# Mixture-of-experts kernel: GpSimd's gathers written out, with index columns read directly from the lists

### What does this kernel compute?

```python
x = x + ga * attn(layernorm(x) * (1 + ca) + sa)          # a state-space mixer; untouched here
h = layernorm(x) * (1 + cb) + sb                          # 8 x 512 tokens of 256
xf = h.reshape(-1, 256)
sel = sigmoid(xf @ expert_sel.T)                          # 64 experts
sel_val, sel_idx = top_k(sel, 4)
gates = zeros((N, 64)).at[arange(N)[:, None], sel_idx].set(sel_val)
hid = einsum('nd,kde->nke', xf, keys)                     # keys 64 x 256 x 128
out = einsum('nke,kev->nv', relu(hid) * gates[:, :, None], values)
x = x + gb * out
```

### What does the change do?

In `run_blocks` GpSimd's loop is written out over all 192 blocks, and each gather takes its column straight from `token_i`; the index tile, its copies, their waits and the semaphore increment ahead of each gather go. In `combine` the loops of all three engines are written out over the 32 tiles, each gather takes its column from `slot_i`, the index tile and VectorE's copies go, and the ring of gathered tiles grows from four to six. The loops of the other engines in `run_blocks` stay.

```diff
@@ run_blocks @@
-            def copy_index(u, it, turns):
-
-                if not isinstance(it, int) or turns > 0:
-                    for r in range(u, u + 4):
-                        pool.wait_ge(gathered[r], 16 * turns)
-                pool.tensor_copy(index[:, u:u + 4], token_i[:, bass.ds(U * it + u, 4)]).then_inc(index_ready, 1)
-
-            copy_index(0, 0, 0)
-
-            def step(u, it):
-                j = U * it + u
-                if u % 4 == 3:
-                    if u == 3:
-                        copy_index(4, it, it)
-                    else:
-                        copy_index(0, it + 1, it + 1)
-                if u % 4 == 0:
-                    pool.wait_ge(index_ready, 2 * it + u // 4 + 1)
-                ring_free(pool, xT_ready, j, U)
-                pool.sem_inc(index_passed, 1)
-                pool.indirect_dma_start(xg[:, u, :], None, h2_dram,
-                                        bass.IndirectOffsetOnAxis(ap=index[:, u:u + 1], axis=0)).then_inc(gathered[u], 16)
-            run(pool, step, 0)
+            for j in range(NBLK):
+                if j >= U:
+                    pool.wait_ge(xT_ready, j - U + 1)
+                pool.indirect_dma_start(xg[:, j % U, :], None, h2_dram,
+                                        bass.IndirectOffsetOnAxis(ap=token_i[:, j:j + 1], axis=0)).then_inc(gathered[j % U], 16)
@@ combine @@
-                for k in range(TOPK):
-                    if k == 0:
-                        pool.wait_ge(index_ready, TT * b + i + 1)
-                        pool.sem_inc(passed, 1)
-                    pool.indirect_dma_start(yg[:, i, k, :], None, y_dram,
-                                            bass.IndirectOffsetOnAxis(ap=index[:, i, k:k + 1], axis=0)) \
-                        .then_inc(gathered[i][k], 16)
-            tiles(pool, gather)
+            for t in range(NT):
+                for k in range(TOPK):
+                    if t >= RING and k == 0:
+                        pool.wait_ge(acc_step, STEPS * (t - RING) + TOPK)
+                    pool.indirect_dma_start(yg[:, t % RING, k, :], None, y_dram,
+                                            bass.IndirectOffsetOnAxis(ap=slot_i[:, t, k:k + 1], axis=0)) \
+                        .then_inc(gathered[t % RING][k], 16)
```

More of the change, by code:

```diff
@@ L1019, in experts @@
         slot_i = ctx.enter_context(nc.sbuf_tensor("slot_i", [P, NT, TOPK], I32))
-        token_i = ctx.enter_context(nc.sbuf_tensor("token_i", [P, NBLK + 4], I32))
+        token_i = ctx.enter_context(nc.sbuf_tensor("token_i", [P, NBLK], I32))
         expert_row = ctx.enter_context(nc.sbuf_tensor("expert_row", [1, NBLK], I32))
@@ L1219, in _ @@
             link(dve.tensor_tensor(steps_to[:, 0:NBLK], steps_to[:, 1:NBLK + 1], steps_to[:, 0:NBLK], ALU.subtract))
-            dve.memset(token_i[:, NBLK:], 0)
-            link(dve.tensor_scalar(token_i[:, 0:NBLK], steps_to[:, 0:NBLK], 0.5, float(TOK // 2), ALU.mult, ALU.add))
+            link(dve.tensor_scalar(token_i[:, :], steps_to[:, 0:NBLK], 0.5, float(TOK // 2), ALU.mult, ALU.add))
 def run_blocks(nc, psum, ident_f, h2_dram, y_dram, weights_sb, token_i, expert_row, weights_loaded):
@@ L1231, in sem @@
             return ctx.enter_context(nc.semaphore(name))
-        index = sb("index", [P, U], I32)
         xg = sb("xg", [P, U, D], F32)
@@ L1238, in run_blocks @@
         yb = sb("yb", [P, 4, D], F32)
-        index_ready = sem("index_ready")
         xT_ready, xT_copied, w_copied = sem("xT_ready"), sem("xT_copied"), sem("w_copied")
@@ L1244, in run_blocks @@
         stored = [sem(f"stored{r}") for r in range(4)]
-        index_passed = sem("index_passed")
         AT_W, AT_X, AT_HID, AT_Y = 4, 6, 7, 8
@@ L1375, in combine @@
 def combine(nc, x_all, mod_dram, y_dram, gates, slot_i, out_tiles):
+    RING = 6
     with ExitStack() as ctx:
@@ L1384, in combine @@
         gb = sb("gb", [P, BATCH, D], F32)
-        index = sb("slot_index", [P, TT, TOPK], I32)
-        yg = sb("y_gathered", [P, TT, TOPK, D], F32)
+        yg = sb("y_gathered", [P, RING, TOPK, D], F32)
         acc = sb("acc", [P, 2, D], F32)
         res = sb("res", [P, 2, D], F32)
-        gb_loaded, index_ready, passed, step_done, res_ready = (
-            sem(n) for n in ("gb_loaded", "slot_index_ready", "slot_index_passed", "acc_step", "res_ready"))
-        gathered = [[sem(f"y_gathered{i}_{k}") for k in range(TOPK)] for i in range(TT)]
+        gb_loaded, acc_step, res_ready = (sem(n) for n in ("gb_loaded", "acc_step", "res_ready"))
+        gathered = [[sem(f"y_gathered{i}_{k}") for k in range(TOPK)] for i in range(RING)]
         out_stored = [sem(f"out_stored{i}") for i in range(2)]
+        STEPS = TOPK + 1
         block = ctx.enter_context(nc.Block())
[L1395 to L1401, removed]
         @block.sync
@@ L1405, in _ @@
             sp.dma_start(gb[:, :, :], mod_dram[:, 5 * D:6 * D].partition_broadcast(P)).then_inc(gb_loaded, 16)
[L1407 to L1411, removed]
+            for t in range(NT):
+                sp.wait_ge(res_ready, t + 1)
+                sp.dma_start(out_tiles[:, t, :], res[:, t % 2, :]).then_inc(out_stored[t % 2], 16)
             for i in range(2):
@@ L1416, in _ @@
         def _(pool):
-            def gather(i, b):
+            for t in range(NT):
                 for k in range(TOPK):
-                    if k == 0:
-                        pool.wait_ge(index_ready, TT * b + i + 1)
-                        pool.sem_inc(passed, 1)
-                    pool.indirect_dma_start(yg[:, i, k, :], None, y_dram,
-                                            bass.IndirectOffsetOnAxis(ap=index[:, i, k:k + 1], axis=0)) \
-                        .then_inc(gathered[i][k], 16)
@@ L1425, in _ @@
-            tiles(pool, gather)
+                    if t >= RING and k == 0:
[3 more added lines that the diff above has]
+                        .then_inc(gathered[t % RING][k], 16)
         @block.vector
         def _(dve):
-            def set_index(i, b):
-                dve.tensor_copy(index[:, i, :], slot_i[:, bass.ds(TT * b + i, 1), :].rearrange("p a k -> p (a k)")) \
-                    .then_inc(index_ready, 1)
@@ L1433, in add_up @@
-            def add_up(i, b, more):
-                t, steps = TT * b + i, TOPK + 1
-                a = acc[:, i % 2, :]
+            for t in range(NT):
+                a = acc[:, t % 2, :]
                 for k in range(TOPK):
-                    gate = gates[:, bass.ds(t, 1), k:k + 1].rearrange("p a k -> p (a k)")
-                    dve.wait_ge(gathered[i][k], 16 * (b + 1))
+                    dve.wait_ge(gathered[t % RING][k], 16 * (t // RING + 1))
+                    y = yg[:, t % RING, k, :]
@@ L1439, in add_up @@
                     if k == 0:
-                        ins = dve.tensor_scalar(a, yg[:, i, k, :], gate, None, ALU.mult)
+                        dve.tensor_scalar(a, y, gates[:, t, k:k + 1], None, ALU.mult).then_inc(acc_step, 1)
                     else:
[L1442 to L1464, removed]
+                        dve.scalar_tensor_tensor(a, y, gates[:, t, k:k + 1], a, ALU.mult, ALU.add).then_inc(acc_step, 1)
+                    dve.wait_ge(acc_step, STEPS * t + k + 1)
+                if t == 0:
+                    dve.wait_ge(gb_loaded, 16)
@@ L1468 @@
+                dve.tensor_tensor(a, a, gb[:, t // TT, :], ALU.mult).then_inc(acc_step, 1)
+                dve.wait_ge(acc_step, STEPS * t + STEPS)
+                if t >= 2:
+                    dve.wait_ge(out_stored[t % 2], 16 * (t // 2))
+                dve.tensor_tensor(res[:, t % 2, :], a, x_all[:, t, :], ALU.add).then_inc(res_ready, 1)
 def kernel(**inputs):
```

### Where does the old version spend its time?

One profiled execution on the slowest core, in us unless ns is written; L12 is line 12 of the kernel. 1 busy time (PEld: TensorE's weight loads), 2 busy tenths in 40 slices (PEclk: granted clock), 3 DMA queues, 4 the chain that ended last, 5 costly groups with the idle time before them and its releaser, 6 DMA issues. The chain is left out here.

```text
span 1367.9 us, 24815 instructions
## 1 busy us (share of the span) xinstructions
PE 851.5 (62%) x6997; PEld 666.1 (49%) x7044; DVE 933.6 (68%) x1493; ACT 832.9 (61%) x1601; POOL 1012.1 (74%) x812
## 2 busy tenths in 40 slices
PE   5277777877877778777767412479989887600000
PEld 2165666766666567665656310147767674400000
DVE  2388998989989798899898557963333332145555
ACT  3678898897888978979866210467777765400000
POOL 2197999999999999999999610027777775377776
PEclk8689999999999999999999955559999999955555
DMA  8412406116043060330610078017767679844444
GB/s 274 77 48 2 125 1 100 54 28 127 1 34 120 26 115 15 29 124 1 105 49 28 1 233 274 0 38 203 202 192 200 189 185 134 133 146 124 129 130 116
DMA packets 156935, 140.53 MB, mean 103 GB/s; under 512 B 78058, under 2 KB 132779, under 8 KB 156595
## 3 DMA queue, kind: packets, MB, share of 16 engines
q1 hardware_dynamic: 141490, 97.46, 27.5%
q0 software_dynamic: 15360, 41.96, 14.7%
HBM read 103.28 MB, written 36.09 MB: 102 GB/s over the span
## 5 line engine op out<-in xcount | busy, mean ns | idle before, releaser
L907 DVE TENSOR_TENSOR_SCAN state<-decay,psum 128x512 f32<-128x512 f32 x512 | 580.2, 1199 | 41.3 <-PE psum L723 36.4
L373 POOL TENSOR_TENSOR state<-state,c_all 128x1024 f32<-128x1024 f32 x256 | 541.0, 2138 | 41.1 <-DVE state L907 39.2
L529 ACT ACTIVATE decay<-delta,a_neg 128x512 f32<-128x512 bf16 x512 | 337.6, 714 | 65.9 <-DVE state L907 60.3
L723 PE MATMUL psum<-ident_f,state 128*128 128x128 f32 x2048 | 287.4, 287 | 25.4 <-ACT y_tok L537 16.5
L711 PE MATMUL psum<-b_diag,duT 128*128 128x128 bf16 x2048 | 168.6, 229 | 148.0 <-DVE state L907 135.6
L723 PEld LDWEIGHTS psum<-ident_f,state 128*128 128x128 f32 x2048 | 236.9, 149 | 29.5 <-ACT y_tok L537 18.0
L1304 POOL DMA_INDIRECT xg<-h_scratch,index x192 | 188.7, 983 | 58.7 <-issue 30.6
L711 PEld LDWEIGHTS psum<-b_diag,duT 128*128 128x128 bf16 x2048 | 128.7, 102 | 200.7 <-DVE state L907 178.2
L1321 DVE COPY w_buf<-weights_sb 128x512 f32 x192 | 86.1, 456 | 192.1 <-PE psum L1370 178.9
L1422 POOL DMA_INDIRECT y_gathered<-y_scratch,slot_index x128 | 125.0, 976 | 53.2 <-issue 31.7
L1363 PE MATMUL psum<-xT,w_buf 128*128 128x128 f32 x768 | 121.7, 282 | 0.0
(11 more groups left out here) (163 smaller groups left out, 1101.8 us busy)
## 6 DMA issues: line engine op xcount, KB each, us to landing
y_scratch<-yb SPq DMA_DIRECT2D x192, 128.0 KB
b_diag<-diag_scratch SPq DMA_DIRECT2D x64, 256.0 KB, 5.1
c_all<-c_scratch SPq DMA_DIRECT2D x32, 512.0 KB, 4.8
weights_sb<-in_keys SPq DMA_DIRECT2D x4, 2048.0 KB, 18.0
weights_sb<-in_values SPq DMA_DIRECT2D x4, 2048.0 KB, 18.1
h_scratch<-h SPq DMA_DIRECT2D x8, 512.0 KB, 3.3
out_dram<-res SPq DMA_DIRECT2D x32, 128.0 KB, 2.4
x_all<-in_x SPq DMA_DIRECT2D x1, 3584.0 KB, 15.2
```

Source lines behind the costliest of these rows:

```text
L373: pool.tensor_tensor(st, st, c_all[:, 2 * g:2 * g + 2, :], ALU.mult).then_inc(pool_done, 1)
L529: ins = act.activation(decay[:, j % DA_RING, i, :], delta[:, c, :], ACT.Exp, scale=a_neg[:, c, n:n + 1])
L723: ins = pe.matmul(y_ps[:, tt * P:(tt + 1) * P], state[:, j % H_RING, i, tt * P:(tt + 1) * P], ident_f[:, :], start=(g == 0 and i == 0 and ...
L907: ins = dve.tensor_tensor_scan(state[:, j % H_RING, i, :], decay[:, j % DA_RING, i, :], scan_in[:, j % 2, i:2 * SEQ:2], 0.0, ALU.mult, ALU ...
```

### How long did it take before?

| what | value |
|---|---|
| median of 3 runs | 1368.22 us (1368.13 to 1369.07) |
| the profiled execution's own time | 1369.68 us |
| its span | 1367.9 us |
| GpSimd's 192 gathers in `run_blocks` | first at 911.0, last at 1182.7 us, 983 ns mean |
| GpSimd's 49 index copies in `run_blocks` | 241 ns mean |
| GpSimd's 128 gathers in `combine` | first at 1198.3, last at 1361.0 us, 977 ns mean |
| VectorE's 32 index copies in `combine` | 28 of them 246 ns mean, 4 of them 164 ns |

### Faster or slower?

The kernel now needs 0.5% less time.

Over 20 runs of each the kernel takes 1362.5 us (1360.12 to 1369.86) after the change and 1369.17 us (1367.51 to 1374.94) before it: a ratio of 0.995, 95% interval 0.9938 to 0.9962, or 6.7 us between the medians.

A forecast was written before the change was run, and what follows sets the result against it. GpSimd's pace at issuing gathers was taken to bound blocks and sum, except in the last fifth of the blocks. Savings of 5 to 7 + 1 + 1, about 7.5 us, gave 1361.0 us, between 1356 and 1366.

The forecast's parts named there:

- The blocks up to gather 162: About 162 expert blocks paced by GpSimd's gathers: 0.13 us saved at each of 40 copies, 5 us, up to 7.
- stalls around copies: Expert blocks: small stalls around the copies may bring the 5 us saved to 7.
- the part that was left alone: Blocks and sum: a gather's 0.95 us and the 0.30 us idle ahead of it, 1.25 us in all, stay.
- the next limit: Expert blocks: TensorE doesn't take over, at 1.2 us a block under the 1.25 to 1.28 us of a gather.
- The last 30 blocks: From about 1126 us, DMA engines full: GpSimd waits for the ring instead, pace stays 1.9 us, nothing won.
- the one repeated row: Last 30 blocks: they hold one repeated row, so DMA engines are full at share 1.02 and only 138 GB/s.
- The sum: Sum's gathers: the larger ring and the missing copies bring at most 1 us by less disturbance.
- The two heads: Stage starts: first copy of the blocks goes, 0.5 us; sum's first gather skips VectorE's copy, 0.5 to 1 us.
- The rival: Written-out code fetched as it goes: 0.05 us on each of 320 gathers gives 1377 us; slower by over 0.2%: 0.08.

### Why the prediction held, and where its steps did not

**The main cause.** The kernel went from 1369.17 to 1362.5 us, by 6.7 us. GpSimd's own pace sets the time of about 162 of the 192 blocks, and the change takes work from it: 40 copies of 0.25 us, each with a gap of 0.16 us, 10.2 us of copying in all, against which the gathers' gaps grew by about 3 us. From the first gather to gather 162 (counted from 0) the blocks took 215.5 us before and 209.2 us after. With the new blocks and the old sum the whole kernel was 0.47% faster than before (interval 0.28 to 0.66%). With the loop written out and the copies kept, that stretch took 213.6 us: the missing copies and their waits are worth 4.4 us or more there, the written-out loop about 1.8 us, by one trace. It is the copies and not their waits for landed gathers: a kernel without copies that waits for landings ahead of every gather (four in flight) had the tokens of block 158 in ScalarE 210.6 us after its first gather, where the kernels with copies took 214.8 to 216.8 us and the other four without them 208.6 to 210.8 us. Set against the whole time, the interval of the kernel with its copies kept (0.9968 to 1.0004) leaves room for a share of the written-out loop of up to 0.3%. The sum's shorter gathers, below, are the second part of the gain.

**The blocks up to gather 162: right.** The prediction took 0.13 us per fourth gather from the gaps and the copy, 5 us in all, and up to 7 us with stalls around copies. It was 6.2 us in the profiled execution and 6.2 to 8.4 us in the four traces of kernels with these blocks. It held because the part that was left alone stayed (the 162 gathers take 0.983 us on average before and 0.987 us after, and the gap ahead of a gather 0.30 us), and because TensorE was indeed not the next limit: after, no gap ahead of these gathers is longer than 0.31 us. Redone with the 0.25 us that these 40 copies take, the copies give 5.8 us, and the stalls were two gaps of 0.74 and 1.75 us ahead of gathers 99 and 113, 2.0 us above the usual 0.16 (behind a copy) and 0.30. Of these 7.8 us about 1.6 us went back in the profiled execution, as gathers that don't follow a copy took longer than 0.96 us more often (20 of them before, 46 after). The four traces differ by 2.2 us, and the length of the gathers makes most of it: their 162 gathers take 157.7 to 160.0 us.

**The last 30 blocks: the step that failed.** The prediction said that with the copies gone GpSimd waits for the ring instead, the pace stays, and nothing is won there. It kept the DMA engines' load and left out what the copies' waits did besides: at each copy they held GpSimd until no more than three gathers were in flight. Without them up to eight are, and the stores of y land late. ScalarE's waits for them between 1126 and 1196 us rose from 7.4 to 13.0 us in the three kernels with copies to 26.6 to 30.8 us in four without, and the stretch from gather 162 to the sum grew from between 71.0 and 71.8 to between 72.8 and 75.8 us. With one wait added that allows four gathers in flight, ScalarE waited for no store. The stretch then took 69.4 us; counted from the row in which ScalarE takes in the tokens of block 158, a mark that doesn't move with the depth of the queue, it took 70.0 us, against 69.8 to 70.8 us with copies and 71.5 to 73.5 us with eight in flight. So the deep queue costs about 1 to 4 us here, and four in flight give that back and no more. How much of it is TensorE's lower clock behind the waits (last section) was not parted. Nor did a run test that the pace of 1.9 us a block comes from the one repeated row, as the prediction had it. The Trainium skill (DMA: Bandwidth & Descriptors, Queues, rings and completion order) has each DMA engine go round its queues packet by packet; from this alone one would not expect a store to suffer from more gathers queued behind one another. The waits of 0 us with four in flight and 26.6 to 30.8 us with eight say otherwise, and the measurement decides; through which queue or buffer the gathers hold the stores back was not measured.

**The sum: mis-sized.** The prediction put the missing VectorE copies and the longer ring at 1 us at most. The sum took 161.9 to 162.7 us in three traces with the old one and 159.1 to 160.3 us in five with the new one, 2.6 us less on average. Both named candidates are out: with VectorE's copies put back it took 159.8 us, and with a ring of four tiles 160.0 us. What is left is that the loops are written out, and the traces show how that can act. The gap ahead of a gather is 0.30 us in all; what changed is that 31 of the 128 gathers took 0.97 us or more before and 2 do after. Before, about once a tile, a gather was stretched, with VectorE's chain late (timeline of before):

```profile
1241.66 1.12 POOL L1422 DMA_INDIRECT y_gathered<-y_scratch,slot_index  x1 [0.30 <-issue]
1242.11 0.42 DVE L1450 TENSOR_TENSOR res<-acc,x_all 128x256 f32<-128x256 f32 x1
1242.45 0.33 DVE L1430 COPY slot_index<-slot_i 128x4 int32 x1
```

The copy starts 0.79 us into the gather, which takes 1.12 us. Of the 31 stretched gathers, 22 have a one-operand instruction of VectorE (this copy or the first product of the next tile) starting 0.59 us or later in them, and the other 9 have one starting in the gap just ahead. After, the same stretch (timeline of after):

```profile
1270.96 0.95 POOL L1388 DMA_INDIRECT y_gathered<-y_scratch,slot_i  x1 [0.30 <-issue]
1271.07 0.42 DVE L1410 TENSOR_TENSOR res<-acc,x_all 128x256 f32<-128x256 f32 x1
1271.42 0.34 DVE L1400 TENSOR_SCALAR acc<-y_gathered,gates 128x256 f32<-128x256 f32 x1
```

VectorE's one-operand instruction starts 0.46 us in, and the gather takes 0.95 us. Of the 32 such instructions after, 28 start 0.37 to 0.51 us into a gather of 0.95 us; the one that starts 0.73 us in goes with a gather of 1.18 us, but one that starts 0.81 us in leaves its gather at 0.95 us, and the second stretched gather (1.06 us) has none in it or ahead of it: the rule holds for most, not for all. With an instruction of two tensor operands on VectorE at the same time (0.11 us in) the gather is not stretched. By the Trainium skill (SBUF — State Buffer, SBUF: two separate sides) some VectorE instructions, an fp32 copy between SBUF tiles among them, lock GpSimd out of a port that it needs to write a gather's descriptors; the trace agrees in that the two engines disturb each other, and adds that this costs GpSimd time, with the exceptions named, when the instruction starts late in the gather or in the gap ahead of it, and not when it starts 0.37 to 0.51 us in. That the written-out loops move VectorE's instruction to the harmless place is argued from these rows; no run moved it alone.

**The two heads: a little less than said.** The prediction gave 0.5 us for the first copy of the blocks and 0.5 to 1 us for the wait for VectorE's copy ahead of the sum. The first gather of the blocks and of the sum each come 0.4 us sooner.

**The rival: no sign of it.** The prediction's other case was that every gather of written-out code pays 0.05 us for the fetching of its instructions, which would have made the kernel slower. The gap ahead of a gather would then have grown; it is 0.30 us as before, in the blocks and in the sum.

So the 7.5 us foreseen and the 6.7 us measured agree partly by luck, because two errors cancel: 1 to 4 us lost behind gather 162 where none was foreseen, and 2.6 us instead of 1 us won in the sum. The terms as written (5 to 7, about 1, at most 1) also add up to 7 to 9 us, with 7.5 near their lower end.

### What carries over to other kernels?

Where an engine does nothing but issue, count each small instruction and its gap at the price that the timeline shows, and multiply only over the stretch that this engine paces. A wait that guards a small buffer can also be what limits the transfers in flight: before removing it, look at which other queue shares the DMA engines, and set the depth on purpose (with four in flight the blocks took 280.6 us, with eight 281.9 to 284.0 us, though the time of the whole kernel did not part the two). When stretches of two kernels are compared, cut them at a mark that means the same work done in both: a gather's issue comes earlier when more are let into flight. When two engines disturb each other, look at where in the longer instruction the shorter one starts, not only at whether both are there.

### What did the runs show of the hardware that was not expected?

- An indirect gather of 128 rows costs GpSimd 0.95 us and 0.30 us of idle time whether its loop is written out or not and whether its index column lies in a tile of 8 or of 192 columns. With a copy ahead of it, the gap is 0.16 us and the gather 0.98 us.
- More gathers in flight made another queue's stores late: ScalarE's waits for them were 0 us with four gathers in flight, 13.0 us with the old copies' waits and 30.8 us with a ring of eight, at DMA shares between 0.95 and 1.03 in all three (windows of 10 us from 1140 to 1180 us).
- While TensorE waited in the hole at 1140 to 1150 us, its granted clock fell from 1.00 to 0.59 in that window of after, that is to the lower of its two levels (1.2 GHz) for most of it; the kernel with four gathers in flight stayed at 1.00 in it. The four matmuls with an expert's keys took 0.71 us ahead of the hole and 1.22 us behind it (timeline of TensorE, after).

```profile
1130.00:1140.00 10.00, 5.67 (x35) 3.97 (x33) 2.26 (x5) 3.21 (x12) 5.94 (x7) 1.00 0.91 123
1140.00:1150.00 10.00, 3.98 (x18) 3.35 (x19) 0.83 (x2) 1.76 (x7) 0.95 (x1) 0.59 0.97 110
```
```profile
1139.99 0.71 PE L1341 MATMUL psum<-xT,w_buf 128*128 128x128 f32 x4 [2.19 <-ACT xT L1310]
1147.37 1.22 PE L1341 MATMUL psum<-xT,w_buf 128*128 128x128 f32 x4 [6.02 <-ACT xT L1310]
```

(The first two are windows of after: length, busy us and instructions of TensorE, its weight loads, VectorE, ScalarE and GpSimd, granted TensorE clock, DMA share, GB/s.)

- Before and in the three other kernels in which GpSimd waits for landings there is one gap of 1.5 to 2.2 us ahead of gather 113; the four kernels without such waits have none longer than the usual 0.30 us. Its cause stays open.
